# Softmax attention: a written rhythm for TensorE's order, the causal mask from 64-row products, and the first batch's queries and keys fetched in the stage before

## The diff under test

- The greedy loop is replaced by a string of letters for each of the two kinds of stage. It is repeated for each head group: f is the next product for a maximum, s a second product, w the product with the values, d a difference, o the turning of a finished output. A number says how many products for maxima go ahead of the first string.
- The causal mask is written by four products of 64 rows and 64 columns (two for each half of the columns, on either row half) in place of two of 128 rows and 128 columns. Their factors come from the host as one table of six 128-wide pieces.
- The query tile is allocated around both stages. The qkv stage fills it and the key tile with their constants (on GpSimd) and fetches the four head groups of the first batch on the SP queue, one group after each of the chunks 3 to 6 of 8. The core stage fetches only from the second batch on.

```diff
@@ -1654,7 +1656,25 @@
         return last
 
 
-def qkv_stage(nc, g, name, w, affine, q_parts, k_parts, values, loaded):
+PAIRS = [(0, 0), (0, 1), (1, 0), (1, 1), (0, 2), (2, 0)]
+QK_ROWS = HD * len(PAIRS)
+TWO_ONES = float(np.uint32(0x3F803F80).view(np.float32))
+GH = 4
+GROUPS = HEADS // GH
+TPB = SEQ // P
+
+
+def fetch_rows(eng, dst, src, side, n, sem):
+
+    b, hq = divmod(n, GROUPS)
+    for r, pair in enumerate(PAIRS):
+        rows = src[pair[side], hq * GH * HD:(hq + 1) * GH * HD, b * SEQ:(b + 1) * SEQ].rearrange("(h y d) t -> y d h t", y=2, d=HD)
+        for y in range(2):
+            at = y * (P // 2) + r * HD
+            eng.dma_start(dst[at:at + HD, hq], rows[y]).then_inc(sem, 16)
+
+
+def qkv_stage(nc, g, name, w, affine, q_parts, k_parts, q_sb, k_sb, values, loaded):
 
 
...
@@ -1684,8 +1706,16 @@
                     sp.wait_ge(s_third[side], c + 1)
                     sp.wait_ge(s_second[side], c + 1)
                     sp.dma_start(dst[:, :, c * CW:(c + 1) * CW].rearrange("j p t -> p j t"), parts[:, c % 2, side]).then_inc(s_stored[c % 2], 16)
+                if FETCH_AT <= c < FETCH_AT + GROUPS:
+                    hq = c - FETCH_AT
+                    for s in s_stored:
+                        sp.wait_ge(s, 32)
+                    sp.wait_ge(s_blank, 2 * (hq + 1))
+                    fetch_rows(sp, q_sb, q_parts, 0, hq, s_fetched)
+                    fetch_rows(sp, k_sb, k_parts, 1, hq, s_fetched)
             for s in s_stored:
                 sp.wait_ge(s, 16 * CHUNKS)
+            sp.wait_ge(s_fetched, 16 * 4 * len(PAIRS) * GROUPS)
 
         @block.gpsimd
...
@@ -1703,6 +1733,9 @@
                     again.power(p, c + 3, (c + 3) % 2)
                 if c + 4 <= last:
                     f.power(p, c + 4, c % 2)
+                if c < GROUPS:
+                    p.memset(q_sb[:, c].bitcast(F32), 0.0).then_inc(s_blank, 1)
+                    p.memset(k_sb[:, c].bitcast(F32), TWO_ONES).then_inc(s_blank, 1)
 
...
+RHYTHMS = {True: (12, "fsffsfwffsfsffwsffdfsfwfsdffsfwsfsfwffsofswfdsofswfsffswsfffswfsffswffssffwffsdsffw"),
+           False: (11, "sfsfwfssffwffdfdfofsfswsfffswsfsffwsfdfffswsfffswfssffwffsfsfwffssfwfsfosfwsfffdswsfffswfsfdfsffwsff"
+                   "sfwfssffwf")}
+
...
@@ -1884,126 +1914,79 @@
             late = firsts[n + 1][:4] if n + 1 < N else []
             early = firsts[n][4:] if n else firsts[n]
             todo += [*early, ("rows", n, 0, 0), *late[:2], ("turn", n, 0, 0), *late[2:], ("split", n, 0, 0)]
-        plain = [e for e in todo if e[0] == "first" and folded(e[1], e[2]) and e[3] == 0]
-        events, at, free = [], {"pe": 0, "act": 0, "dve": 0}, {}
-        ring, wide, done = [], [], {}
-        first = second = weigh = diff = 0
-        moves, norms = [], []
-        span = [CW - off for _, _, off, _ in steps]
...
-            options = []
-            while first < len(todo) and todo[first][0] in ("rows", "split"):
-                e = todo[first]
-                n = e[1]
-                events.append(e)
-                if e[0] == "rows":
-                    done[e] = dve(0, 250)
-                else:
-                    done["turn", n, 0, 0] = dve(done["turned", n], 1250) - 500 + NOTE
-                    done["known", n] = at["dve"] + 5000
-                first += 1
-            if first < len(todo):
...
+        todo = collections.deque(todo)
+        plain = collections.deque(e for e in todo if e[0] == "first" and folded(e[1], e[2]) and e[3] == 0)
+        events, norms = [], collections.deque()
+        products = 0
+
+        def small():
+            while todo and todo[0][0] in ("rows", "split"):
+                events.append(todo.popleft())
+
+        def difference():
+            if plain:
+                _, n, u, _ = plain.popleft()
+                events.append(("diff", n, u, 0))
+
+        def normalise():
+            events.append(("norm", *norms.popleft()[1], 0))
+
+        def maximum():
+            nonlocal products
+            small()
+            if not todo:
+                return
+            if plain and todo[0] == plain[0]:
+                difference()
+            events.append(todo.popleft())
+            products += 1
+            if norms and norms[0][0] <= products:
+                normalise()
+            small()
+
+        def weigh(step):
+            if step >= 0:
+                n, k = divmod(step, N2)
+                events.append(("weigh", n, k, 0))
                 if k in ends:
+                    events.append(("move", n, ends.index(k), 0))
+
+        def put_out(chunk):
+            nonlocal products
+            if chunk >= 0:
+                events.append(("out", *divmod(chunk, 2), 0))
+                norms.append((products + 3, divmod(chunk, 2)))
+                products += 1
+
+        ahead, rhythm = RHYTHMS[causal]
+        while ("split", 0, 0, 0) not in events:
+            if plain and plain[0] in list(todo)[:3]:
+                difference()
+            maximum()
+        for _ in range(ahead):
+            if plain and plain[0] in list(todo)[:3]:
+                difference()
+            maximum()
+        for n in range(N):
+            seconds = itertools.product(range(N2), range(2))
+            steps_done, chunks_done = itertools.count(n * N2 - 1), itertools.count(2 * n - 1)
+            for letter in rhythm:
+                if letter == "f":
+                    maximum()
+                elif letter == "d":
+                    difference()
+                elif letter == "s":
+                    events.append(("second", n, *next(seconds)))
+                elif letter == "w":
+                    weigh(next(steps_done))
+                elif letter == "o":
+                    put_out(next(chunks_done))
+            while not todo and norms:
+                normalise()
+        weigh(N * N2 - 1)
+        put_out(2 * N - 1)
+        normalise()
+        assert not todo and not plain and not norms
         return events
...
-     s_zero, s_ones, s_low, s_knegs) = (
+     s_zero, s_low, s_knegs) = (
         st.sem(n) for n in ("first", "first_read", "row", "row_turned", "left", "neg", "m_stored", "m_loaded", "filled", "wide", "weighed", "moved",
-                            "turned", "normed", "recip", "vals", "zero", "ones", "low", "k_neg"))
...
-        dst, src = ((q_sb, q_parts), (k_sb, k_parts))[side]
-        for r, pair in enumerate(PAIRS):
-            rows = src[pair[side], hq * GH * HD:(hq + 1) * GH * HD, b * SEQ:(b + 1) * SEQ].rearrange("(h y d) t -> y d h t", y=2, d=HD)
-            for y in range(2):
-                at = y * HALF + r * HD
-                eng.dma_start(dst[at:at + HD, hq], rows[y]).then_inc(s_loaded[hq], 16)
 
     with st.block() as block:
         @block.sync
         def _(sp):
             def load(n):
                 hq = n % GROUPS
-                if n >= GROUPS:
-                    sp.wait_ge(s_filled, spot["second", n - GROUPS, N2 - 1, 1] + 1)
-                else:
-                    sp.wait_ge(s_zero, hq + 1)
-                    sp.wait_ge(s_ones, hq + 1)
-                fetch_rows(sp, 0, n)
-                if n >= 2:
-                    fetch_rows(sp, 1, n)
-                if n >= GROUPS:
-                    for y in range(2):
-                        at = y * HALF + QK_ROWS
...
                     at = y * HALF + QK_ROWS
                     sp.dma_start(q_sb[at:at + 3, hq], rows[y]).then_inc(s_mld, 16)
 
-            for n in range(3):
-                load(n)
             maxima(0)
             for n in range(N):
-                if n + 3 < N:
+                if GROUPS <= n + 3 < N:
                     load(n + 3)
                 if n + 1 < N:
                     maxima(n + 1)
 
         @block.gpsimd
         def _(p):
-            for hq in range(GROUPS):
-                p.memset(q_sb[:, hq].bitcast(F32), 0.0).then_inc(s_zero, 1)
             p.memset(vals[:], 0.0).then_inc(s_zero, 1)
-            p.wait_ge(s_zero, GROUPS + 1)
+            p.wait_ge(s_zero, 1)
 
             def turn_sign(n):
                 hq = n % GROUPS
-                p.wait_ge(s_loaded[hq], fetched(n))
+                if n >= GROUPS:
+                    p.wait_ge(s_loaded[hq], fetched(n))
...
@@ -2186,10 +2150,13 @@
                         pe.wait_ge(s_knegs, n + 1)
                     if spot[e] >= 2:
                         pe.wait_ge(s_wide, spot[e] - 1)
+                    both = turns(last, later)
                     if causal:
-                        for side in range(2):
-                            pe.matmul(into[:, side, w - P:w], g.mask_k, g.identb[:], start=True, stop=False, skip_group_check=True)
-                    both = turns(None if causal else last, later)
+                        for part, side in itertools.product(range(2), both):
+                            rows, _ = lane(side)
+                            cols = slice(part * HALF, (part + 1) * HALF)
```

(133 more changed lines are left out.)

3 lines of the change are left out of this document (removed).

## The computation

```python
        qkv = (xn @ qkv_w + qkv_b).reshape(b, s, 3, H, HD)
        qkv = jnp.transpose(qkv, (2, 0, 3, 1, 4))
        q, k, v = (qkv[0], qkv[1], qkv[2])
        scores = jnp.einsum('bhqd,bhkd->bhqk', q, k) / np.sqrt(HD).astype(np.float32)
        causal = jnp.triu(jnp.ones((s, s), dtype=bool), 1)
        scores = jnp.where(causal[None, None], -jnp.inf, scores)
        attn_w = jax.nn.softmax(scores, axis=-1)
        attn = jnp.einsum('bhqk,bhkd->bhqd', attn_w, v)
...
        attn = jnp.einsum('bqhd,bkhd->bhqk', q, k) / jnp.sqrt(jnp.float32(QKV_DIM)).astype(X.dtype)
        attn = jax.nn.softmax(attn, axis=-1)
        out = jnp.einsum('bhqk,bkhd->bqhd', attn, v).reshape(B, S, NUM_HEADS * QKV_DIM)
```

## Where the time went without the edit

| | us |
|---|---|
| median of 3 runs | 3920.37 (3920.09 to 3925.88) |
| profiled execution, its own time | 3914.25 |
| its span in the profile | 3912.3 |
| TensorE busy | 3224.3 (82%) |
| VectorE busy | 2530.1 (65%) |
| ScalarE busy | 1969.5 (50%) |
| GpSimd busy | 1093.4 (28%) |

### Profiler output for the unedited kernel

The page is one execution under the profiler, slowest core; times in us unless marked ns, Lnnn a source line. Parts: engine busy times, 40 slices in busy tenths (PEclk is TensorE's granted clock), DMA queues, the critical chain, the costliest instruction groups (busy, mean ns, idle before and its releaser), DMA issues. The chain is left out here.

```text
span 3912.3 us, 61621 instructions
## 1 busy us (share of the span) xinstructions
PE 3224.3 (82%) x20135; PEld 2013.7 (51%) x20135; DVE 2530.1 (65%) x7074; ACT 1969.5 (50%) x2835; POOL 1093.4 (28%) x1121
## 2 busy tenths in 40 slices
PE   4559999977566966999999779689677986997898
PEld 2423333344355852222222468567565875886687
DVE  8877777477785457888889364554566445544553
ACT  1237777765222534998989535223221333643454
POOL 3434441021343642000000146347301760000000
PEclk8879999988786987999999889799877998998899
DMA  1043331000012123000000311401202112000100
GB/s 50 1 106 113 106 118 48 2 1 1 22 55 75 48 72 91 26 19 27 19 25 5 156 32 48 142 25 52 65 1 75 49 45 97 0 0 1 54 0 22
DMA packets 88047, 185.11 MB, mean 47 GB/s; under 512 B 24512, under 2 KB 43008, under 8 KB 84688
## 3 DMA queue, kind: packets, MB, share of 16 engines
q1 hardware_dynamic: 60032, 115.04, 9.0%
q0 software_dynamic: 26576, 64.79, 5.5%
q10 hardware_dynamic: 1152, 1.57, 0.2%
HBM read 119.92 MB, written 60.82 MB: 46 GB/s over the span
## 5 line engine op out<-in xcount | busy, mean ns | idle before, releaser
L2257 ACT ACTIVATE core_pr<-core_two 128x1024 f32<-128x1024 f32 (+3 forms) x896 | 792.9, 936 | 113.0 <-PE core_two L2221 108.0
L2295 DVE TENSOR_REDUCE core_mx<-core_one 128x1 f32<-128x512 f32 x778 | 496.8, 684 | 73.9 <-PE core_one L2179 67.6
L2179 PE MATMUL core_one<-arena,core_q_sb 64*128 64x512 bf16 (+3 forms) x1472 | 407.5, 360 | 74.7 <-DMA core_q_sb<-q_parts 42.9
L2233 PE MATMUL core_ps_o<-core_pr,core_vals 128*32 128x512 f32 (+3 forms) x3584 | 436.3, 559 | 1.2 <-ACT core_oT L2268 0.7
L2221 PE MATMUL core_two<-core_q_sb,arena 64*128 64x512 bf16 (+3 forms) x1792 | 364.9, 361 | 14.2 <-ACT core_pr L2257 11.3
L2179 PEld LDWEIGHTS core_one<-arena,core_q_sb 64*128 64x128 bf16 x1472 | 112.0, 95 | 338.6 <-DVE core_mx L2295 153.3
L2113 POOL COPY core_vals<-arena 128x288 f32<-128x288 f32 x32 | 14.6, 457 | 788.7 <-PE core_ps_o L2233 788.7
L2289 DVE CUSTOM_DVE_ANT_0 core_junk<-core_one,core_over 128x512 bf16<-128x512 f32 (+4 forms) x334 | 203.9, 643 | 38.2 <-PE core_one L2179 37.4
L2263 ACT ACTIVATE core_over<-core_two 128x1024 f32<-128x1024 f32 (+4 forms) x167 | 159.7, 957 | 124.1 <-PE core_two L2199 103.8
L2292 DVE CUSTOM_DVE_ANT_0 core_junk<-core_one,behind 128x128 bf16<-128x128 f32 (+1 forms) x360 | 157.8, 462 | 75.8 <-PE core_one L2179 74.8
L2221 PEld LDWEIGHTS core_two<-core_q_sb,arena 64*128 64x128 bf16 x1792 | 90.8, 93 | 204.2 <-ACT core_pr L2257 108.6
(11 more groups left out here) (548 smaller groups left out, 7939.1 us busy)
## 6 DMA issues: line engine op xcount, KB each, us to landing
arena<-expert_out SPq DMA_DIRECT2D x64, 256.0 KB, 3.1
core_q_sb<-q_parts SPq DMA_DIRECT2D x384, 32.0 KB
arena<-k_parts SPq DMA_DIRECT2D x336, 32.0 KB
expert_rows<-arena SPq DMA_DIRECT2D x16, 512.0 KB, 11.5
core_w_raw<-in_m_up POOLq DMA_DIRECT2D x25, 256.0 KB, 3.6
m_hi<-core_w_hi POOLq DMA_DIRECT2D x25, 256.0 KB, 2.4
m_lo<-core_w_lo POOLq DMA_DIRECT2D x25, 256.0 KB, 3.1
q_parts<-qkv_parts SPq DMA_DIRECT2D x16, 384.0 KB, 2.6
```

Source lines behind the costliest of these rows:

```text
L2179: pe.matmul(one[bank[e]][:, 0:width], q_sb[rows, hq, pair, qt * P:(qt + 1) * P], k_sb[rows, hq, pair, kc * CW:kc * CW + width], start=True ...
L2233: mm = pe.matmul(ps_o[h * 32:(h + 1) * 32, off:CW], vals[:, hq % 2, j, h, :], pr[:, k % 2, h // 2, h % 2, off:CW], start=(j == 0), stop=(k ...
L2257: a.activation(pr[:, k % 2, i, :, off:CW], two[spot[e] % 2][:, :, off:CW], ACT.Exp, scale=HD ** -0.5).then_inc(s_wide, 1)
L2295: v.tensor_reduce(at, scores, AX.X, ALU.max).then_inc(s_read, 1)
```

## A guess before measuring

TensorE was taken to set the pace in the causal stage, with all three engines close in the plain one. Masks -45, fetches +10 and rhythm -5 gave about -40 us: 3880 us, range 3835 to 3915.

## Measured

The edit saved 1.9% of the run time.

The changed kernel takes 3847.20 us, the median of 4 runs (3843.10 to 3852.71); before it was 3920.23 us beside it. The ratio is 0.9814, interval 0.9802 to 0.9826: 73 us gained, nearly twice the 40 that were forecast.

What follows compares the result with a forecast made beforehand.

Steps and rivals of the forecast that it cites:

- 45 us gained by the masks: Causal stage: 64-row masks bring a head group from about 30 us to 27, over 16 groups about 45 us.
- 10 lost by the fetches: Start of both core stages: 96 fetches on one queue delay the first product by 2 and 7 us, about 10.
- 5 gained by the order: Plain stage: the fixed rhythm gains 5 us; a worse order could lose as much as a better one gains.
- The mechanism: TensorE, causal stage: going from half-array to full-array rows costs 0.1 to 0.2 us on top of a mask pair.
- The rows that the forecast read it from: TensorE before, causal stage: ahead of masks, two 128-column products take 0.23 us together, three of 384 columns 0.60.
- The saving of one mask: Causal stage: a masked product costs about 0.35 us, as four small products about 0.1; 320 masks, 80 us of TensorE.
- the cap: Causal stage: ScalarE and VectorE, 77% busy, limit the 80 us of TensorE time saved to about 45 us.
- the forecast's 27: Causal stage: the time in us a head group takes with the new masks, from about 30.
- 3 us of room in each plain group: Plain stage: with ScalarE 90% busy in a group of about 39 us, a better order has 3 us to gain.
- 33 us for 96 fetches: SP queue, qkv stage: 36 fetches issue in 12.4 us, so 96 take 33, with later chunks' stores waiting among them.
- forecast was 41: Fourth chunk's store to first product, both times: 41 us, from 33 fetching, 4 storing, 4 landing and changing stage.
- The forecast's case for slower: Both core stages: fixed rhythm loses 1.5 us per group over 32 groups, mask saves only 10: 3970 us; slower 0.12.

## Looking back

### Why the forecast had the side right and half the size

Forecast were 3880 us, from 45 us gained by the masks, 10 lost by the fetches, 5 gained by the order. Measured were 3847. By the traces the masks gained 61 us (under the old order; 54 under the new), the order 29 (with the new masks), and the fetches lost 18 to 20; together that is about 71 of the 73. The time was inside the range given (3835 to 3915), but no term of the sum was of its true size: both gains and the loss were put too low. That these errors made up for each other in part is luck.

- **The main cause is the mask.** With the two 128-row mask products put back and all else of the change kept, the kernel took 3898.7 us in place of 3847.2, and the causal stage 486.8 us in place of 432.5. With the old order the masks are worth as much: 499.6 us of causal stage with neither part of the change, 439.0 with 64-row masks under the greedy order.
- **The mechanism was the one forecast: going between products of 64 rows and of 128.** With 64-row mask products made 128 columns wide, as many columns in each row half as before, a head group (one of a stage's 16 steps) took 25.8 us; with 64 columns 25.4, with 128 rows 28.6. Seven eighths of the gain is thus not columns. Seen singly: from a pair of 256-column products on the row halves to a mask pair of 128 rows it is 0.21 us (507.49 to 507.70 in the trace with 128-row masks), and 0.12 us to a mask of 64 rows (507.08 to 507.20 in the trace after the change), so 0.09 us is the way in. From a pair of 128-column products it is 0.16 us and 0.07, again 0.09. The 128-row pair then holds TensorE 0.22 us where four 64-row products of the same width hold it 0.13, another 0.09 for the way out. The Trainium skill, TensorEngine Tiling (Array Packing), section Key Properties, says that a change of the tiling mode drains TensorE while a change of tile doesn't; the trace agrees, with these two times.
- **The rows that the forecast read it from showed something else in part.** It took the going from 64 to 128 rows to cost 0.1 to 0.2 us, from two 128-column products that held TensorE 0.23 us ahead of a mask and three of 384 columns that held it 0.60. Both masks start 0.05 to 0.06 us after an exponential of ScalarE ends (502.42 and 503.46 for masks at 502.47 and 503.52): they waited for ScalarE to leave a buffer. In the trace with 128-row masks under the new order, where they don't, the same distances are 0.16 and 0.47 us. That the estimate came out near the 0.09 us of each way was luck.
- **The saving of one mask was near, and the cap too low.** The forecast had 0.25 us saved for each of 320 masks, 80 us in all, of which ScalarE and VectorE let 45 through. Between two 64-row products a mask does save about 0.25 us (0.09 on the way in, and a hold of 0.06 us for 0.22). Measured are 3.2 to 3.8 us for the 20 masks of a group, 0.16 to 0.19 us each. Some of the masks stand right behind a product with the values, itself of 128 rows, and save only the 0.16 us: 6 of 20 under the old order, 2 under the new. That leaves an estimated 4.5 and 4.8 us a group by these prices, more than the 3.8 and 3.2 measured. The rest points to ScalarE: after the change 11 of a group's 28 products for it start 0.05 to 0.07 us after one of its instructions ends, against 4 before and 3 with 128-row masks under the new order. At 503.61, after the change, the three 384-column products ahead of a 64-row mask take 0.50 us for that reason, longer than the 0.47 ahead of a 128-row one. How much these waits add up to wasn't measured. So something was held back, as forecast, but not so much: ScalarE and VectorE, 77% busy in a group of 29.6 us, have 22.8 us of work in it, well below the 25.8 that the masks alone brought; the forecast's 27 had no row behind it.
- **The order was put at 5 us and is worth 29.** With the greedy order back under the changed kernel the plain stage takes 674.6 us for 652.4 and the causal one 439.0 for 432.5. The forecast saw 3 us of room in each plain group, and gave the rhythm a tenth of it. Half came: 40.1 to 38.7 us. In the plain stage ScalarE had waited 22.9 us in 400 for the difference products, up to 1.2 us at a time; with the rhythm it waits 1.6, and with the greedy order back 22.9 again. VectorE's waits for the first products moved along, from 34.7 to 21.4 us, so which of the two set the pace stays open. Those waits stood in the trace of before; the forecast made no term of them. Why the greedy loop puts these products late wasn't tried.
- **The fetch was forecast as a loss, and is a bigger one: 18 to 20 us for 10.** A transfer that is moved ahead of the stage boundary sat in a queue that was needed there: 24 fetches and two stores take the SP queue about 10.2 us, longer than the 3 to 8 us in which the qkv stage finishes a chunk, so its last stores waited. The forecast had 33 us for 96 fetches, 0.34 each; the 12 of the keys kept that (4.05 us), those of the queries took 4.7 to 5.6 us. From the fourth chunk's store to the first product it came to 45.0 us (41.3 to the last store, where the forecast had 37, and 3.7 behind it, where it had 4) and 44.3 us, forecast was 41, and 39.2 and 33.7 had been before. With the fetches back in the core stage, on two queues, the kernel took 3827.8 us: TensorE stands waiting 22 us in full view there, and the kernel is 19 us faster by the medians, 25 by the ratios to the kernel before (0.9750 and 0.9814). The Trainium skill, DMA: Bandwidth & Descriptors, section Rules for kernel authors, says that spreading DMAs over issuing engines saves only issue time. Issue time is what the trace shows on the path here: the SP queue issues without a pause until the last store, while before, 60 issues took 12.4 us on two queues. The run with the fetches back changes the stage and the number of queues at once; the fetches in the earlier stage on a second queue weren't tried.
- **The forecast's case for slower didn't come.** A fixed string for every head group was to starve ScalarE and VectorE in turn. With the string and the 128-row masks a causal group takes 28.6 us, with the greedy order and the same masks 29.6.

### What to carry to other kernels

Count the changes between 128-row and 64-row products on TensorE and not only the columns: each cost 0.09 us here, so the mask product in the middle of half-array work was better written for the half-array, even at twice as many instructions. Before a long distance between two starts is read as the price of such a change, see whether another engine's instruction ended just before the second of them: two of the distances that the forecast read were waits for ScalarE. Before a transfer is moved ahead into an earlier stage, add up its issues on the queue that the earlier stage needs; a wait of 22 us that the page shows was cheaper than hiding it. Where three engines are near full, look in the waits for one product that is always late; an order written by hand got 1.4 us a group there that the modelled one had left.

### What was not expected

- Four 64-row products of 64 columns hold TensorE 0.06 us, and of 128 columns 0.12 to 0.13 us, with their four weight loads. Twice the columns take twice the time, so the four weight loads, the same number in both, add little.
- TensorE is busy 97.1% before, 98.8% after and 99.9% with the 128-row masks under the rhythm: the busy share stands near full while a group takes 29.6, 25.4 and 28.6 us, so it doesn't tell how much can be had from TensorE. Changes between row modes and some waits for ScalarE stand in it as busy time.
- The 12 products with the values of each group, 128 rows too, still pay the way in: from the start of two 512-column second products to them it is 0.30 us (500.85 to 501.15 with the 128-row masks), where such a pair takes 0.22 us before other 64-row products. If the way out costs as much, which these traces don't show for them, 0.08 to 0.09 us for each way, 12 times two, is an estimated 2 us of the 25.4 us of a group. It wasn't tried.
